# A two-layer decoder kernel: filler products taken out of the last units of the first attention, routing work brought forward, ScalarE tables loaded ahead, and a new order in the last experts

### What is the reference?

```python
x = x + L0_attn(layernorm(x))           # gated heads, causal_ctx and meta_ctx attentions, 4 heads of 32 in the last two
x = x + L0_xattn(layernorm(x), ctx)     # scores, softmax, @ v, @ Wo
x = x + L0_ffn(layernorm(x))            # 8 routed + 2 shared experts
x = x + L1_attn(layernorm(x))           # fake-quantised attention
x = x + L1_xattn(layernorm(x), ctx)     # 16 heads, then relu(out @ W1 + b1) @ W2 + b2
x = x + L1_ffn(layernorm(x))            # 16 routed experts + a shared one

# L0_ffn
raw = einsum('bsd,ed->bse', x, centroids)
routing_scores, balanced = sigmoid(raw), sigmoid(raw + routing_bias)
_, top_idx = top_k(balanced, 2)
top_w = softmax(take_along_axis(routing_scores, top_idx))
h_r = gelu(einsum('bsd,efd->bsef', x, Wfc_r))      # shared experts alike, without weights
routed_out = einsum of (h_r @ Wproj_r) with the combine weights

# L1_ffn
scores = softmax(xf @ Wg.T); wk, idx = top_k(scores, 2)
h = u * silu(g)                                    # u, g halves of xf @ W1
z = einsum('te,teh,ehd->td', cw, h, W2); ys = gated_mlp(xf @ Ws1) @ Ws2
```

### What was edited?

In the first attention the 13 `("K", 2, 3)` steps at units 177 to 189 are gone. `WideCross` gets two steps. RAW makes the routing scores of a batch (PE), copies them and adds the bias (DVE); for batch 0 it stands after the last T, ahead of D. FIRST splits the weights of the first expert (ACT and DVE) at the list's end, with a dummy sigmoid behind it. In the first experts the routing scores of batch 0 and the first split are gone from the start, `fc(0)` goes ahead of the `mc_Wout` product, the sigmoids come first on ACT with a dummy GELU behind them, and PROBS, VALUES, OUT, STATS2 and TURN2 of batch 1 stand one step later each.

In the second cross-attention STATS of batch 0 goes from unit 31 to behind the E step of job 6, with a dummy exponential behind it; a RAW step with scores, `shift` and exponential of batch 0 is put at the end, and a dummy silu ahead of the first splits. In the last experts TURN comes first, the relu layer's steps one m earlier, STATS and TURN_H too, silu ahead of the tail's reads on ACT; softmax and top2 of batch 0 stand at DVE's start, ahead of the second weight split; its combine at m = 1 (it was 4) and `turn_combine` at m = 2 (4). For batch 1 the exponential is at m = 8 (9), top2 at m = 9 (10). The number of products, other than the 26 fillers, stays.

```diff
...
     extras["after", ("A", held, 3)] = [("X", 0, X.Q)]
     extras["after", ("A", held + 1, 1)] = [("X", 0, X.SCORES)]
     extras["after", ("M", held + 1, 0)] = [("K", 4, 3)]
-    for at in range(177, 190):
-        extras.setdefault(at, []).append(("K", 2, 3))
     for at, step in ((178, X.PROBS), (182, X.VALUES), (186, X.OUT), (191, X.STATS2)):
         extras.setdefault(at, []).append(("X", 0, step))
     extras["after", ("E", len(jobs) - 1, 0)] = [("X", 0, X.TURN2)]
-    extras["end"][1:1] = [("X", 0, X.LOW)]
+    extras["after", ("T", len(jobs) - 1, 0)] = [("X", 0, X.LOW), ("X", 0, X.RAW)]
...
     bufs = (*attention_buffers(sb, "0", st), tok_a, tok_b, ft_a, c_ft)
     att = GatedAttention(K, stk, PROLOGUE, bufs, jobs, 2, prologue, extras, (held,), W, col, row, wide)
@@ -1291,6 +1295,7 @@
...
-    NORM, TURN, Q, SCORES, PROBS, VALUES, OUT, STATS2, TURN2, LOW, KV = range(11)
+    NORM, TURN, Q, SCORES, PROBS, VALUES, OUT, STATS2, TURN2, LOW, KV, RAW, FIRST = range(13)
+    EXPERTS = 8
...
+        elif i == self.RAW:
+            pe.wait_ge(n["h_high"], b + 1)
+            for t in tiles:
+                last = nc.tensor.matmul(K.ps[:, bank, t * self.EXPERTS:(t + 1) * self.EXPERTS],
+                                        K.h_ft[:, b * S + t * P:b * S + (t + 1) * P], W["L0_ffn_centroids"][:, :],
+                                        start=True, stop=True, skip_group_check=True)
+            last.then_inc(n["raw_done"], 1)
...
+        elif i == self.FIRST:
+            nc.scalar.copy(self.first[:, HIGH, :], self.wfc[:, self.EXPERTS, :]).then_inc(n["w_high"], 1)
...
+        elif i == self.RAW:
+            dve.wait_ge(n["raw_done"], b + 1)
+            nc.vector.tensor_copy(self.raw[:, t, :],
+                                  K.ps[:, bank, 0:TPB * self.EXPERTS].rearrange("p (t e) -> p t e", e=self.EXPERTS)) \
+                .then_inc(n["raw_out"], 1)
+            dve.wait_ge(n["raw_out"], b + 1)
+            nc.vector.tensor_tensor(self.biased[:, t, :], self.raw[:, t, :],
+                                    self.routing_b[:, :].unsqueeze(1).broadcast_to([P, TPB, self.EXPERTS]), ALU.add) \
+                .then_inc(n["biased"], 1)
+        elif i == self.FIRST:
+            dve.wait_ge(n["w_high"], 1)
+            nc.vector.tensor_tensor(self.first[:, LOW, :], self.wfc[:, self.EXPERTS, :], as_f32(self.first[:, HIGH, :]),
+                                    ALU.subtract).then_inc(n["w_low"], 1)
...
-    NORM_AT, STATS2_AT = 3, 19
-    STEPS = {6: wide.TURN, 8: wide.Q, 10: wide.SCORES, 13: wide.PROBS, 15: wide.VALUES, 17: wide.OUT, 21: wide.TURN2}
+    NORM_AT, STATS2_AT = 3, 20
+    STEPS = {6: wide.TURN, 8: wide.Q, 10: wide.SCORES, 14: wide.PROBS, 16: wide.VALUES, 18: wide.OUT, 22: wide.TURN2,
+             24: wide.RAW}
     BANKS = {step: 6 + i % 2 for i, step in enumerate(STEPS.values())}
-    RAW_AT = 24
+    SIGMOIDS_AT = 25
...
+    def split(k):
+        return wide.first if k % WS == 0 else wfc2[:, k % WS - 1, :, :]
...
                 last.then_inc(n["hid_used"], 1)
-            raw_scores(0)
-            nc.tensor.matmul(K.ps[:, 6, :], W["L0_attn_mc_Wout"][:, :], ft_a[:, meta], start=True, stop=True) \
-                .then_inc(n["meta_done"], 1)
             for m in range(M + LAG):
                 if m < M:
                     fc(m)
+                if m == 0:
+                    nc.tensor.matmul(K.ps[:, 6, :], W["L0_attn_mc_Wout"][:, :], ft_a[:, meta], start=True, stop=True) \
+                        .then_inc(n["meta_done"], 1)
                 if m == 2:
                     pe.wait_ge(n["attended"], 1)
...
-            act.wait_ge(ffn0_loaded, 32)
-            cut_high(act, 0)
+            sigmoids(0)
+            nc.scalar.activation(K.warm[:, :], K.eps[:, :], ACT.Gelu)
             cut_high(act, 1)
-            sigmoids(0)
...
-            cut_low(dve, 0)
-            biased(0)
...
                 if g == 5:
-                    biased(1)
+                    step(wide.RAW)
...
+        elif i == self.RAW:
+            pe.wait_ge(n["h_high"], b + 1)
+            for t in range(TPB):
+                last = nc.tensor.matmul(K.ps[:, bank, t * self.EXPERTS:(t + 1) * self.EXPERTS],
+                                        K.h_ft[:, b * S + t * P:b * S + (t + 1) * P], self.centroids[:, :],
+                                        start=True, stop=True, skip_group_check=True)
+            last.then_inc(n["raw_done"], 1)
...
+        elif i == self.RAW:
+            act.wait_ge(n["shifted"], b + 1)
+            prob = self.prob[:, b * TPB:(b + 1) * TPB, :]
+            nc.scalar.activation(prob, prob, ACT.Exp).then_inc(n["exp_done"], 1)
...
+        elif i == self.RAW:
+            t, width = slice(b * TPB, (b + 1) * TPB), self.EXPERTS
+            scores = K.ps[:, bank, 0:TPB * width].rearrange("p (t e) -> p t e", e=width)
+            dve.wait_ge(n["raw_done"], b + 1)
+            nc.vector.tensor_reduce(self.red[:, 0, t], scores, AX.X, ALU.max).then_inc(n["max_done"], 1)
+            dve.wait_ge(n["max_done"], b + 1)
+            nc.vector.tensor_tensor(self.prob[:, t, :], scores,
+                                    self.red[:, 0, t].unsqueeze(2).broadcast_to([P, TPB, width]), ALU.subtract) \
+                .then_inc(n["shifted"], 1)
...
             self.tail.scalar(act, b, i, self.bank_of.get(step))
+            if i == self.tail.STATS:
+                self.K.nc.scalar.activation(self.K.warm[:, :], self.K.eps[:, :], ACT.Exp)
...
-    extras = {at: [("Y", 0, step)] for at, step in ((24, tail.TURN), (25, tail.UP_A), (26, tail.UP_B), (28, tail.DOWN),
-                                                    (31, tail.STATS))}
+    extras = {at: [("Y", 0, step)] for at, step in ((24, tail.TURN), (25, tail.UP_A), (26, tail.UP_B), (28, tail.DOWN))}
+    extras["after", ("E", len(jobs) - 2, 0)] = [("Y", 0, tail.STATS)]
     extras["after", ("E", len(jobs) - 1, 0)] = [("Y", 0, tail.TURN_H)]
-    extras["end"] = [("Y", 0, tail.LOW)]
+    extras["end"] = [("Y", 0, tail.RAW), ("Y", 0, tail.LOW)]
...
             nc.scalar.activation(K.warm[:, :], K.eps[:, :], ACT.Exp)
             att.scalar(act)
+            nc.scalar.activation(K.warm[:, :], K.eps[:, :], ACT.Silu)
             for k in range(3):
                 tail.split_high(act, k)
...
-    TAIL = {0: tail.TURN, 1: tail.UP_A, 2: tail.UP_B, 3: tail.DOWN, 6: tail.TURN_H}
-    TAIL_BANK = {tail.TURN: 1, tail.UP_A: 1, tail.UP_B: 6, tail.DOWN: 1, tail.TURN_H: 1}
-    STATS_AT, LOW_AT, RAW_AT = 5, 7, 7
-    EXP_AT, COMB_AT = (1, 9), (AHEAD - 1, 10)
-    SPREADS = {AHEAD - 1: (1, 2), AHEAD: (3, 4), **{m: (m - 1,) for m in range(AHEAD + 1, M + 1)}}
+    ACC, COMB_BANK = (0, 1), (7, 1)
+    TAIL = {0: tail.UP_A, 1: tail.UP_B, 2: tail.DOWN, 5: tail.TURN_H, 6: tail.RAW}
+    TAIL_BANK = {tail.TURN: 1, tail.UP_A: 1, tail.UP_B: 6, tail.DOWN: 1, tail.TURN_H: 1, tail.RAW: 1}
+    STATS_AT, EXP_AT, COMB_AT = 4, 8, (2, 10)
+    SPREADS = {3: (1, 2), **{m: (m - 1,) for m in range(4, M + 1)}}
...
-            raw(0)
+            tail.tensor(pe, 1, tail.TURN, TAIL_BANK[tail.TURN])
             for m in range(M + LAG):
                 if m < M:
                     up(m)
                 if m in TAIL:
                     tail.tensor(pe, 1, TAIL[m], TAIL_BANK[TAIL[m]])
-                if m == RAW_AT:
-                    pe.wait_ge(tail.n["h_high"], NB)
-                    raw(1)
...
+            tail.scalar(act, 1, tail.TURN, TAIL_BANK[tail.TURN])
             for m in range(M):
-                if m in TAIL:
-                    tail.scalar(act, 1, TAIL[m], TAIL_BANK[TAIL[m]])
                 if m == STATS_AT:
                     tail.scalar(act, 1, tail.STATS, None)
-                if m in EXP_AT:
-                    b = EXP_AT.index(m)
-                    act.wait_ge(n["shifted"], b + 1)
-                    nc.scalar.activation(prob[:, tiles_of(b), :], prob[:, tiles_of(b), :], ACT.Exp) \
-                        .then_inc(n["exp_done"], 1)
+                if m == EXP_AT:
+                    tail.scalar(act, 1, tail.RAW, None)
...
+                if m in TAIL and TAIL[m] != tail.RAW:
+                    tail.scalar(act, 1, TAIL[m], TAIL_BANK[TAIL[m]])
...
             tail.split_low(dve, 0)
-            shift(0)
+            softmax(0)
+            hot = run(tiles_of(0))
             tail.split_low(dve, 1)
             step(tail.TURN)
-            hot = None
             for m in range(M + 1):
                 if m == 1:
-                    softmax(0)
-                if m == 2:
-                    hot = run(tiles_of(0))
+                    combine(0, hot)
                 if m == 3:
                     step(tail.DOWN)
                     step(tail.STATS)
-                if m == 4:
-                    combine(0, hot)
                 if m == STATS_AT + 1:
                     step(tail.TURN_H)
-                if m == LOW_AT:
+                if m == 6:
                     step(tail.LOW)
-                if m == 8:
```

(9 more changed lines are left out.)

99 lines of the change are left out of this document (40 added, 59 removed).

### Where does the old version spend its time?

How to read it: one execution, slowest core, us unless ns; L and a number is a source line. 1 busy time by engine, 2 the same in 40 slices (tenths; PEclk the granted TensorE clock), 3 DMA queues, 4 the chain that set the end, 5 groups by cost and what they waited for, 6 DMA issues and landing times. The chain is left out here.

```text
span 703.0 us, 9478 instructions
## 1 busy us (share of the span) xinstructions
PE 591.0 (84%) x3333; PEld 326.4 (46%) x3333; DVE 418.1 (59%) x859; ACT 385.2 (55%) x679; POOL 95.4 (14%) x99
## 2 busy tenths in 40 slices
PE   2379799989998798989999996389888868986878
PEld 1112233322334565879998984011222145445756
DVE  8268677667722824545654236878997185446554
ACT  2246866666665246747664430357898614755421
POOL 7200200110001004500000000597000000011000
PEclk9659999999999998999999996569999889989999
DMA  5333300642063303000000000000000002000000
GB/s 155 90 44 48 91 2 1 88 63 33 12 290 53 38 1 116 1 1 1 1 1 3 13 1 0 0 2 0 2 2 2 1 0 94 5 1 1 1 15 16
DMA packets 14786, 22.69 MB, mean 32 GB/s; under 512 B 3524, under 2 KB 9908, under 8 KB 14356
## 3 DMA queue, kind: packets, MB, share of 16 engines
q1 hardware_dynamic: 12916, 15.54, 11.2%
q10 hardware_dynamic: 1824, 6.55, 2.4%
HBM read 9.99 MB, written 0.52 MB: 15 GB/s over the span
## 5 line engine op out<-in xcount | busy, mean ns | idle before, releaser
L536 DVE TENSOR_REDUCE negmax<-ps 128x2 f32<-128x1024 f32 x96 | 113.9, 1221 | 40.9 <-PE ps L467 40.4
L583 ACT ACTIVATE probs<-ps 128x512 f32<-128x512 f32 x192 | 106.4, 598 | 42.2 <-PE ps L486 40.0
L1829 PEld LDWEIGHTS ps<-experts,hid 128*128 128x128 f32 x640 | 83.6, 193 | 7.0 <-issue 1.0
L583 ACT ACTIVATE probs_q<-ps,score_scale 128x512 f32<-128x512 f32 x128 | 78.2, 688 | 14.6 <-PE ps L486 13.2
L1829 PE MATMUL ps<-experts,hid 128*128 128x128 f32 x640 | 85.1, 277 | 0.0
L536 DVE TENSOR_REDUCE negmax_q<-ps 128x2 f32<-128x1024 f32 x64 | 74.8, 1220 | 6.0 <-PE ps L467 5.5
L864 PE MATMUL ps<-experts,wfc 128*128 128x512 f32 x240 | 78.2, 436 | 0.0
L1912 ACT ACTIVATE hid<-ps 128x512 f32<-128x512 f32 x80 | 47.1, 598 | 50.3 <-PE ps L864 50.2
L467 PE MATMUL ps<-gated 64*128 64x512 bf16 x128 | 29.2, 427 | 20.3 <-DMA gated<-parts 9.2
L2015 DVE SCALAR_TENSOR_TENSOR x_tok<-ps,comb,x_tok 128x128 f32<-128x128 f32 x64 | 18.0, 345 | 46.8 <-PE ps L1829 46.8
L864 PEld LDWEIGHTS ps<-experts,wfc 128*128 128x128 f32 x240 | 41.3, 198 | 5.2 <-issue 1.0
(11 more groups left out here) (368 smaller groups left out, 920.0 us busy)
## 6 DMA issues: line engine op xcount, KB each, us to landing
q_wide<-parts SPq DMA_DIRECT2D x12, 256.0 KB, 5.7
k_wide<-parts SPq DMA_DIRECT2D x12, 256.0 KB, 7.1
experts<-in_L_ffn_Wfc_dram ACTq DMA_DIRECT2D x1, 2560.0 KB, 9.5
experts<-in_L_ffn_Wproj_dram ACTq DMA_DIRECT2D x1, 2560.0 KB, 16.7
gated<-parts SPq DMA_DIRECT2D x18, 128.0 KB, 2.4
qs_x<-crossing SPq DMA_DIRECT2D x5, 256.0 KB, 3.0
w<-in_L_ffn_W_dram SPq DMA_DIRECT2D x1, 1024.0 KB, 5.4
square_weights<-in_squares_dram SPq DMA_DIRECT2D x1, 768.0 KB, 7.2
```

Source lines behind the costliest of these rows:

```text
L536: nc.vector.tensor_reduce(maxima, scores, AX.X, ALU.max, negate=True).then_inc(self.a_max_done, 1)
L583: nc.scalar.activation(self.probs[0:size, g % self.P_SLOTS, :], ps[0:size, self.B_BANK + g % self.B_SLOTS, :], ACT.Exp, scale=scale).then_ ...
L1829: last = nc.tensor.matmul(K.ps[:, y_bank(g), i * P:(i + 1) * P], hid[:, m % SLOTS, i * P:(i + 1) * P], wproj[:, FT * e + f, :], start=(f = ...
```

### How long did it take before?

| What | Value |
|---|---|
| Median of 3 runs | 704.65 us (703.98 to 707.83) |
| The profiled execution | 704.7 us, its span 703.0 us |
| PE busy | 591.0 us, 84% |
| DVE busy | 418.1 us, 59% |
| ACT busy | 385.2 us, 55% |
| Mean granted TensorE clock | 0.922 |

### Did it help?

The edit saved 1.3% of the run time.

The changed kernel takes 696.24 us (median of 20 runs, 693.13 to 704.93); the kernel before, beside it, 704.93. The ratio is 0.9867, 95% interval 0.9844 to 0.9889: **faster by 1.3%**. Some executions run in a second, slower state at a lower granted clock: ratios and intervals here leave them out, medians take them in. The forecast was 692.2, with a range of 688.5 to 699.0: the sign is right and the median lies in the range, 4.0 us above the point. The profiled execution took 694.07 us (span 692.3), 10.6 less than the profiled one of before and 1.9 above the point. So there are two things to explain: 1.9 us within one trace, and the 2.2 us by which the median stands above that trace.

A forecast was written before the change was run, and what follows sets the result against it. PE, busiest at 591.0 of 703.0 us, was taken as the bound, with waits and low clock at the seams: 704.7 - 4.9 + 1.2 - 1.55 - 1.5 - 5.7 = 692.2 us; range 688.5 to 699.

The forecast's parts named there:

- Step 1: First attention, units 177 to 189: without fillers T comes sooner and the clock stays up, minus 4.9 us.
- rival (c): First attention: without fillers the clock falls to 1.2 GHz up to the last V, kernel 709.0 us; chance 0.05.
- Step 2: Seam to first experts: fc(0) 0.1 later, mc_Wout product 1.06 behind it, slower clock 0.6; plus 1.2 us.
- Step 3: First experts: PROBS one step later shortens PE's wait, minus 1.55 us, and the clock holds, minus 1.5.
- Step 4: Second cross-attention's end and last experts: block starts 2.5 us later, but in all minus 5.7 us.
- The bound: Last experts: gain at least 2 us if up(1) and up(2) are held longer; upper bound 7.5.
- The forecast's own range: Whole kernel: 689 to 695.5 us, said to come from the bounds of steps 2 to 4.
- Rival (d): Table loads ahead of block ends cost about 1.28 us more each, kernel 697.3 us; chance 0.04.
- Rival (a): Last experts: DVE's new order gives most back, only 2 of 5.7 us stay, kernel 696.0; chance 0.14.
- The signs of being wrong: Clock falling between 248 and 264, up(1) to up(3) starting over 3.7 us apart, or seam over 2.5 us longer.

The follow-up runs named there:

- the second trace: The changed kernel run once more, unchanged, for another trace; this execution took 698.7 us.
- no_silu: The changed kernel without the dummy Silu at the end of the second cross-attention's block; median 699.29 us, ratio 0.9866.
- probs_at_13: The changed kernel with PROBS, VALUES, OUT, STATS2 and TURN2 of batch 1 at their old places in the first experts; median 699.96 us, ratio 0.9910.

### Why the prediction came out as it did

**Step 1, the fillers: right.** 4.91 us for 4.9, T 12.68 after B for 12.7, V first at 251.07 for 250.9 + 0.3, the clock 1.00. What it missed is that the bare pause, called a risk in rival (c) and then priced at 5 in 100, is a matter of the execution and not of the kernel: the same code holds its clock in some traces and not in others, so the case should have entered the forecast as a spread of the median. It cost 2.8 us in the second trace and not 16.8. The falls begin at the pause of 1.95 us and not among the B steps, which go round their three banks at 1.00 from B to T in the first trace. The Trainium skill (TensorE: Matmul & The Clock Gate, "A second HAM failure mode: psum-queue depth-cycling") would have them come from the short idle times between such groups; these rows don't bear that out here.

**Step 2, the seam: right in its number by luck, wrong in its cause.** 1.48 for 1.2, `fc(0)` 10.27 after T for 10.1, the clock low for 6.8 us, within 7 to 9 but for 0.2. But the comparison was with the one trace whose old seam was itself at its slow end. Against the old seam as four other traces show it, the move costs about 3 us. The step counted what the chain on ACT adds and called it nearly even with what leaves the block; it didn't ask whether PE would have had work in that time. Nor do its terms add up: 0.1, 1.06 and 0.6 are 1.8, and 1.2 went into the sum.

**Step 3, PROBS: right.** 3.30 for 3.05, the wait 0.82 for 0.8, no fall behind it; undoing it alone gives back 3.14.

**Step 4, the end: right in kind, its size off.** The block started where predicted (2.49 later after TURN for 2.5), but `up(1)`, in the clock of before, at 632.60 + 6.36 = 638.96 and not at 636.8. The term that failed is DVE's chain ahead of the second split: I took its operations at 0.26 apart from the earlier trace rows, a stretch without POOL. Beside POOL's memset and selects four of them take 2.2 us more. The bound named this (DVE sharing the start with POOL's work), the value left it out. The rest of the walk took 0.8 of this back, half of it since TURN_H waited for 1.37 and not 1.8: `up(10)` was 1.4 late and the last combine 1.4: 4.27 for 5.7. The wait of 4.37 stayed, as forecast.

**Sum.** 0.3 from a later start, 0.3 at the seam, -0.25 at PROBS, 0.1 between, 1.4 at the end: together 1.85 of the 1.9 us between point and trace. The forecast's own range doesn't follow from its bounds: those of steps 2 to 4 add up to 689.0 and 699.0, not 695.5. The other 2.2, from the trace to the median, goes with the clock: its mean was 0.924 in the run of 694.07 and 0.921 in those of 696.24. The traces show three places where it varies (near 248, at 470 to 500, in the last block); which of them makes the median of the 20 runs isn't shown. **Rival (d)** fell: each new load ahead of a block's end takes 1.30 us to the next start (269.61 to 270.91, 623.06 to 624.35), so the drain of 1380 ns that the Trainium skill gives in "ScalarE: Activation LUTs", "What ACT_TABLE_LOAD costs", isn't seen. **Rival (a)** fell too, at 4.27 against 2.

**The signs of being wrong.** In the first trace the clock held from 248 to 264; in the second it was low from 247.5 to 254.2, so that sign came in a part of the executions. `up(2)` to `up(3)` is 3.78 us, just over the 3.7. The seam took 1.48 us more than in the trace of before, under the 2.5, but 2.6 to 3.2 more than in the four other traces of the old order.

### What carries over to other kernels?

Work moved ahead of a block's end is free only if the engine that waits there has other work to do: ask what PE will be doing, not what ACT saves later. When DVE's operations have two inputs in SBUF, look at what POOL reads at the time before taking their duration from another stretch. And mark off a trace into distances between fixed operations, in more than one execution of the kernel before, since one trace of before can be off by more than the part that is costed against it.

### What did the runs show of the hardware that was not expected?

- The clock's falls went with the time at which the program reached a place, and not only with what it did there. With the same instructions up to 247 us, a low stretch early in the program that ended 1.5 to 2 us sooner went with a fall at 247 in all five unfilled traces, and four with the later end had none. no_silu, with its early end at 44.8, fell behind the pause as well; probs_at_13, with the later end at 51.8, is the exception. The link is seen, its cause is open.
- The low stretches come in very different lengths at one place: behind the pause 3.5 us with the fillers (one trace), 3.2 in two traces and 6.8 to 13.5 in four without; at the seam 3.5 with the old order (four of five traces) and 6.8 to 7.0 with the new one (all eight).
- A DVE operation of 0.22 us took 1.04 beside one select of POOL, and three such operations with one copy made the last block's start 2.2 us longer.
